# Router weights turned by TensorE, gates built from the mailbox bank, one-column roots with per-partition scalars, GpSimd adds head by head

## What was changed

Four edits, made together.

- **Router.** `~wcol` becomes the step `wcol` with the mailbox: PE turns one partition of `w_row` with eight transposes of one row into eight columns, and DVE copies the mailbox twice, 8 columns each. The eight products and the copy of line 2086 are gone from the step; the latter moves to the setup.
- **Gates.** ACT's copies of `mod0` and `mod1` and the step `~gates0` are gone. DVE reads the mailbox itself: for `mod0` a copy, an addition and three operations on 256 columns, for `mod1` those three alone. The mailbox is free when DVE is through.
- **Roots.** `rmsnorm` uses `rsqrt_column`: as many operations as before, but the Newton steps are `tensor_scalar` whose second column is a per-partition scalar. `rsqrt` of the layer norms stays.
- **Adds.** Each of POOL's 320 adds becomes two, one for each head, of half the columns; the second waits for the first.

The lists of steps become one shorter for each batch (63 to 62, 64 to 63), and the late list has one step with a mailbox more, so that nearly every side step lands in another slot, most of them one earlier.

```diff
@@ -127,11 +127,11 @@
-MOD0 = ["mod0", "~gates0"]
+MOD0 = ["mod0"]
...
-MOD_ATTN = ["~lnb_a", "~lnb_b", "lnb0", "lnb1", "w0", "w1", "~wcol", "~larger0", "~larger1", "nb", "~sel", "thr", "slots", "~pick", "gather", "idx",
+MOD_ATTN = ["~lnb_a", "~lnb_b", "lnb0", "lnb1", "w0", "w1", "wcol", "~larger0", "~larger1", "nb", "~sel", "thr", "slots", "~pick", "gather", "idx",
@@ -813,7 +813,9 @@
                     sv = p_sum[(2 * n + c) % 3][:, :, lo:]
-                    pool.tensor_tensor(sv, sv, ring0[SLOT[m]][:, :, 0:HALF - lo], ALU.add).then_inc(sem("added"), 1)
+                    pool.tensor_tensor(sv[:, 0, :], sv[:, 0, :], ring0[SLOT[m]][:, 0, 0:HALF - lo], ALU.add).then_inc(sem("added0"), 1)
+                    pool.wait_ge(sem("added0"), NA * n + ADDED[m])
+                    pool.tensor_tensor(sv[:, 1, :], sv[:, 1, :], ring0[SLOT[m]][:, 1, 0:HALF - lo], ALU.add).then_inc(sem("added"), 1)
@@ -1068,8 +1069,14 @@
                     yield f"w{c}"
-                for s in ("~wcol", "~larger0", "~larger1"):
-                    yield s
+                side_free(("wcol", b))
+                read_out(pe, ("w1", b))
+                for t in range(T):
+                    last = pe.transpose(side[:, t:t + 1], w_row[0:1, t * P:(t + 1) * P], eye[0:1, 0:1])
+                last.then_inc(sem("side_mm"), 1)
+                yield "wcol"
+                yield "~larger0"
+                yield "~larger1"
                 side_free(("nb", b))
@@ -1530,16 +1537,9 @@
             def mod0_side(b):
-                filled(act, ("mod0", b))
-                copy(mod0[b % 2][:, :, :].rearrange("p a d -> p (a d)"), side[:, :]).then_inc(sem("side_out"), 1)
                 yield "mod0"
-                yield "~gates0"
             def add1_side(m):
-                if m:
-                    act.wait_ge(sem("x_final"), T // 2 * m)
-                filled(act, ("mod1", m))
-                copy(mod1[:, :, :].rearrange("p a d -> p (a d)"), side[:, 0:2 * D]).then_inc(sem("side_out"), 1)
                 yield "mod1"
@@ -1877,6 +1877,7 @@
             link(dve.tensor_scalar(an, an, 3.1415925, -3.1415925, ALU.min, ALU.max))
+            link(dve.tensor_copy(extra[:, :, 1], const("row")))
             dve.memset(extra[:, :, 0:1], 0.0).then_inc(sem("setup_dve"), 1)
@@ -1892,6 +1893,17 @@
                     link(dve.scalar_tensor_tensor(dst, t_, 1.5, cur, ALU.add, ALU.mult))
+                    cur = dst
+
+            def rsqrt_column(dst, src, bits, t_):
+
+                link(dve.tensor_scalar(bits, src.bitcast(I32), 1, None, ALU.logical_shift_right))
+                link(dve.tensor_scalar(bits, bits, -1.0, RSQRT_MAGIC, ALU.mult, ALU.add))
+                cur = bits.bitcast(F32)
+                for _ in range(3):
+                    link(dve.tensor_scalar(t_, cur, cur, -0.5, ALU.mult, ALU.mult))
+                    link(dve.tensor_scalar(t_, t_, src, 1.5, ALU.mult, ALU.add))
+                    link(dve.tensor_scalar(dst, t_, cur, None, ALU.mult))
                     cur = dst
@@ -1923,13 +1935,11 @@
-            def gates(mod, g):
+            def gates(dst, g):
                 ga = tmp[:, 0:2 * D].rearrange("p (a d) -> p a d", a=2)
-                link(dve.scalar_tensor_tensor(ga, g, -1.0, g, ALU.mult, ALU.max))
-                link(dve.tensor_scalar(ga, ga, 0.25, None, ALU.max))
-                link(dve.tensor_scalar(g, g, 0.0, 2.0, ALU.is_ge, ALU.mult))
-                link(dve.tensor_scalar(g, g, -1.0, None, ALU.add))
-                link(tt(g, g, ga, ALU.mult))
+                link(dve.tensor_scalar(dst, g, 0.0, 0.5, ALU.is_ge, ALU.subtract))
+                link(dve.scalar_tensor_tensor(ga, dst, 4.0, g, ALU.mult, ALU.mult))
+                return dve.scalar_tensor_tensor(dst, ga, 0.5, dst, ALU.max, ALU.mult)
@@ -1973,23 +1983,28 @@
                 filled(dve, step)
-                dve.wait_ge(sem("gates0"), a + 1)
+                read_out(dve, ("mod0", a))
                 residual(xs3[a % 3], c, side[:, :], mod0[a % 2][:, 0, :]).then_inc(sem("side_out"), 1)
...
             def mod0_side(b):
+                m = mod0[b % 2]
+                filled(dve, ("mod0", b))
+                new = side[:, :].rearrange("p (a d) -> p a d", a=4)
+                link(dve.tensor_copy(m[:, 1, :], new[:, 1, :]))
+                link(dve.tensor_scalar(m[:, 2, :], new[:, 2, :], 1.0, None, ALU.add))
+                gates(m[:, 0::3, :], new[:, 0::3, :]).then_inc(sem("side_out"), 1)
+                read_out(dve, ("mod0", b))
                 yield "mod0"
-                read_out(dve, ("mod0", b))
-                m = mod0[b % 2]
-                gates(m, m[:, 0::3, :])
-                dve.tensor_scalar(m[:, 2, :], m[:, 2, :], 1.0, None, ALU.add).then_inc(sem("gates0"), 1)
-                yield "~gates0"
...
                 x = xs3[m % 3]
+                if m:
+                    dve.wait_ge(sem("x_final"), T // 2 * m)
+                filled(dve, ("mod1", m))
+                gates(mod1[:, :, :], side[:, 0:2 * D].rearrange("p (a d) -> p a d", a=2)).then_inc(sem("side_out"), 1)
+                read_out(dve, ("mod1", m))
                 yield "mod1"
-                read_out(dve, ("mod1", m))
-                gates(mod1, mod1[:, :, :])
                 yield "ctxT0"
@@ -2072,19 +2087,17 @@
                 filled(dve, ("lnb1", b))
-                dve.wait_ge(sem("gates0"), b + 1)
+                read_out(dve, ("mod0", b))
                 dve.wait_ge(sem("ln_b_h"), T * (b + 1))
...
                 yield "w1"
-                read_out(dve, ("w1", b))
-                for t in range(T):
-                    dve.scalar_tensor_tensor(ties[:, t, :], w_row[:, t * P:(t + 1) * P], 1.0, eye, ALU.mult, ALU.mult, accum_out=w_col[:, t:t + 1]).then_inc(sem("w_col"), 1)
-                dve.wait_ge(sem("w_col"), T * (b + 1))
-                link(dve.tensor_copy(extra[:, :, 0], w_col[:, :]))
-                link(dve.tensor_copy(extra[:, :, 1], const("row")))
-                yield "~wcol"
+                filled(dve, ("wcol", b))
+                link(dve.tensor_copy(extra[:, :, 0], side[:, 0:T]))
+                dve.tensor_copy(w_col[:, :], side[:, 0:T]).then_inc(sem("side_out"), 1)
+                read_out(dve, ("wcol", b))
+                yield "wcol"
                 if b:
@@ -2140,7 +2153,7 @@
                     link(dve.tensor_scalar(nvar[:, 0:1], nvar[:, 0:1], RMS_EPS, None, ALU.add))
-                    rsqrt(rstd[:, 0:1], nvar[:, 0:1], nbits[:, 0:1], ntmp[:, 0:1])
+                    rsqrt_column(rstd[:, 0:1], nvar[:, 0:1], nbits[:, 0:1], ntmp[:, 0:1])
                     dve.scalar_tensor_tensor(hn[:, :], src, rstd[:, 0:1], ln_rows[:, n, :], ALU.mult, ALU.mult).then_inc(sem("hn"), 1)
...
                 rmsnorm(xs[:, :], 0)

```

More of the change, by code:

```diff
@@ L490, in adaln_kernel @@
                  den_stored den_loaded inv_den inv_stored inv_loaded o_norm out_mm res_a
-                 ln_a_h ln_b_h ln_c_h ln_d_h gates0 w_col larger thr_part sel trig_rep pick mask_pick hn rot_s k_diag mask_sel sc_max sc_exp proc
+                 ln_a_h ln_b_h ln_c_h ln_d_h larger thr_part sel trig_rep pick mask_pick hn rot_s k_diag mask_sel sc_max sc_exp proc
                  split_h split_m split_l rope1 rest1
                  s1_mm row_max1 nmax_hl mrow1_mm mrow1 st1_mm expd1 pv1 o1_raw ctx_raw ctx1
-                 lg_sub lg_exp coef halved moe gated x_final
+                 lg_sub lg_exp coef added0 halved moe gated x_final
         """.split() + [f"scratch_{a}{part}" for a in "qk" for part in "hml"] + [f"stacks{g}" for g in range(NG)] + [f"x_in{n}" for n in range(3)]
@@ L1588, in mod_side @@
                     yield f"w{c}"
-                for s in MOD_ATTN[MOD_ATTN.index("~wcol"):MOD_ATTN.index("pickT0")]:
+                for s in MOD_ATTN[MOD_ATTN.index("wcol"):MOD_ATTN.index("pickT0")]:
                     yield s
@@ L1975, in add_out @@
                 filled(dve, step)
-                dve.wait_ge(sem("gates0"), a + 1)
+                read_out(dve, ("mod0", a))
                 residual(xs3[a % 3], c, side[:, :], mod0[a % 2][:, 0, :]).then_inc(sem("side_out"), 1)
             def mod0_side(b):
-                yield "mod0"
-                read_out(dve, ("mod0", b))
-                m = mod0[b % 2]
-                gates(m, m[:, 0::3, :])
-                dve.tensor_scalar(m[:, 2, :], m[:, 2, :], 1.0, None, ALU.add).then_inc(sem("gates0"), 1)
-                yield "~gates0"
+                m = mod0[b % 2]
[5 more added lines that the diff above has]
+                read_out(dve, ("mod0", b))
+                yield "mod0"
             def add1_side(m):
                 x = xs3[m % 3]
+                if m:
[3 more added lines that the diff above has]
+                read_out(dve, ("mod1", m))
                 yield "mod1"
-                read_out(dve, ("mod1", m))
-                gates(mod1, mod1[:, :, :])
                 yield "ctxT0"
```

## What the kernel has to compute

```python
x = L0_attn_x                                             # (4, 1024, 128)
mod = (_silu(L0_c) @ L0_wmod).reshape(L0_c.shape[0], 6, 1, -1)
ga = (2 * (ga >= 0) - 1) * jnp.maximum(jnp.abs(ga), 0.25)  # gb the same
x = x + ga * _L0_attn_ref(h, ...)      # causal, 16 heads of 64
x = x + gb * _L0_ffn_ref(h, ...)       # the router picks the 127 best of 1024 tokens
x = x + ga * _L1_attn_ref(h, ...)      # full, 16 heads of 8
x = x + gb * _L1_ffn_ref(h, ...)       # 2 of 8 experts a token
...
def rmsnorm(x, g):                     # in _L0_ffn_ref, twice
    return x * jax.lax.rsqrt(jnp.mean(x * x, -1, keepdims=True) + 1e-06) * g
weights = (x @ router_w)[..., 0] + router_b[0]            # one number a token
sel_mask = (weights > thr[:, None]).astype(x.dtype)
```

## The kernel as it stood

| what | value |
|---|---|
| median of three executions | 2725.14 us |
| the profiled execution, its own time | 2733.0 us |
| its span, first to last instruction | 2731.2 us |
| mean granted TensorE clock | 0.918 |
| busy: PE, DVE, ACT, POOL | 2183.8, 1627.4, 1276.4, 804.2 us |
| POOL's 320 adds of line 816 | 548.9 us |

### Profiler output for the unedited kernel

One profiled execution on the slowest core, in us unless ns is written; L12 is line 12 of the kernel. 1 busy time (PEld: TensorE's weight loads), 2 busy tenths in 40 slices (PEclk: granted clock), 3 DMA queues, 4 the chain that ended last, 5 costly groups with the idle time before them and its releaser, 6 DMA issues.

```text
span 2731.2 us, 39653 instructions
## 1 busy us (share of the span) xinstructions
PE 2183.8 (80%) x14753; PEld 896.9 (33%) x14757; DVE 1627.4 (60%) x2829; ACT 1276.4 (47%) x2289; POOL 804.2 (29%) x618
## 2 busy tenths in 40 slices
PE   3989998899777887889868778888877677667876
PEld 2434443444321133444312123344432222121112
DVE  3454446556678556555676745655576776487732
ACT  1433333343358743343347763233336466537873
POOL 0665563443500033443411103443343000001203
PEclk9999998999899998989989998898998898869999
DMA  3000001001110010000210000000021100110000
GB/s 79 15 23 15 20 23 35 23 27 35 35 42 14 1 30 12 15 19 27 66 40 20 12 4 27 19 15 27 12 65 38 47 1 16 59 34 3 5 3 8
DMA packets 81199, 69.14 MB, mean 25 GB/s; under 512 B 46672, under 2 KB 62800, under 8 KB 80496
## 3 DMA queue, kind: packets, MB, share of 16 engines
q1 hardware_dynamic: 81008, 66.60, 9.0%
HBM read 57.58 MB, written 8.98 MB: 24 GB/s over the span
## 4 chain that ended last, share of the span: by engine, by line
PE 61%; DVE 22%; ACT 9%; issue 6%; SPq 2%; DMA 1%; POOL 0%; ACTq 0%; POOLq 0%; DVEq 0%
PE banks L875 59%; DVE pmax L2342 5%; ACT ring L1765 3%; DVE part_max L1943 2%; ACT p_sum L1765 1%; ACT room L1572 1%; SPq L666 1%; DVE ntmp L1892 1%; PE banks L1014 1%; DVE ntmp L1847 1%; DVE pick L2083 1%; DVE rstd L1894 1%; DVE h L1911 1%; DVE room L2092 1%; DVE stats L1899 1%
## 5 line engine op out<-in xcount | busy, mean ns | idle before, releaser
L816 POOL TENSOR_TENSOR p_sum<-p_sum,ring 128x1024 f32<-128x1024 f32 (+3 forms) x320 | 548.9, 1715 | 810.5 <-PE banks L875 453.0
L2342 DVE TENSOR_REDUCE pmax<-banks 128x2 f32<-128x1024 f32 x512 | 610.5, 1222 | 187.9 <-PE banks L875 184.6
L1943 DVE TENSOR_REDUCE part_max<-banks 128x2 f32<-128x1024 f32 (+3 forms) x384 | 365.8, 958 | 336.7 <-PE banks L875 334.2
L875 PE MATMUL banks<-ring,v 128*9 128x512 f32 (+4 forms) x2816 | 565.5, 581 | 0.0
L875 PE MATMUL banks<-qT,kT 64*128 64x512 f32 (+4 forms) x2048 | 468.3, 521 | 100.1 <-DVE pmax L2342 52.4
L1765 ACT ACTIVATE ring<-banks 128x512 f32<-128x512 f32 x768 | 416.3, 596 | 144.7 <-PE banks L875 141.5
L1524 ACT ACTIVATE ring<-banks 128x1024 f32<-128x1024 f32 (+3 forms) x320 | 245.7, 768 | 473.9 <-PE banks L875 468.6
L875 PE MATMUL banks<-oT 64*128 64x512 bf16 x1024 | 185.2, 397 | 91.6 <-ACT ring L1765 41.7
L875 PEld LDWEIGHTS banks<-qT,kT 64*128 64x128 f32 (+1 forms) x2048 | 147.7, 169 | 325.0 <-issue 101.5
L875 PE MATMUL banks<-p_sum,v 128*9 128x512 f32 (+1 forms) x768 | 220.4, 644 | 31.9 <-DVE oT L1964 26.3
L847 POOL TENSOR_TENSOR room<-room 128x512 f32<-128x512 f32 x32 | 40.6, 1270 | 691.5 <-ACT room L1572 691.5
(11 more groups left out here) (270 smaller groups left out, 2624.7 us busy)
## 6 DMA issues: line engine op xcount, KB each, us to landing
inv_bc<-softmax_inverses SPq DMA_DIRECT2D x64, 256.0 KB, 4.0
w_qk<-in_L_attn_w_qkv SPq DMA_DIRECT2D x64, 64.0 KB, 2.1
low<-in_L_ffn_attention_mask SPq DMA_DIRECT2D x4, 1024.0 KB, 6.1
stage<-rope_constants SPq DMA_DIRECT2D x4, 1024.0 KB, 4.8
x_b<-in_L_attn_x SPq DMA_DIRECT2D x4, 512.0 KB, 4.6
w_v<-in_L_attn_w_qkv SPq DMA_DIRECT2D x32, 64.0 KB, 2.1
stage<-in_L_ffn_w SPq DMA_DIRECT2D x8, 256.0 KB, 6.2
out<-x_b SPq DMA_DIRECT2D x16, 128.0 KB, 1.8
```

What stands on the lines that cost most here:

```text
L816: pool.tensor_tensor(sv, sv, ring0[SLOT[m]][:, :, 0:HALF - lo], ALU.add).then_inc(sem("added"), 1)
L875: return pe.matmul(dst, lhsT, rhs, start=start, stop=stop)
L1943: dve.reduce_max(part_max[:, :, t, c], banks[MAX_PAIR[m]][:, :, 0:w], AX).then_inc(sem("row_max"), 1)
L2342: dve.reduce_max(pmax1[:, :, g, t, c], banks[(0, 3)[USE1[b]["max", m] % 2]][:, :, :], AX).then_inc(sem("row_max1"), 1)
```

## On the chip

The kernel now needs 2.9% less time.

The changed kernel took 2650.82 us (median of four executions, 2640.42 to 2652.64) against 2727.06 us (2724.52 to 2730.5): a ratio of 0.9712, 95% interval 0.9683 to 0.974, that is 71 to 86 us less. The profiled execution took 2649.56 us, its span is 2647.8 us, its mean granted clock 0.936 (0.918 before).

The account below looks back on a forecast made before the run. PE, with its standstills for DVE, was taken to set the end. Terms −18.4, −32.7, −3 and −6 sum to −60: 2673 us profiled, 2665 against the median, range 2645 to 2690, chance 0.62.

Parts of the forecast that it names:

- router: Router's step on DVE, turned on PE instead: stalls go and clock returns, −18.4 us, between −33 and −5.
- roots: One-column Newton operations with a per-partition scalar: stalls behind six chains shrink, −32.7 us, from −49 to +5.
- gates: DVE's gate operations reading the bank: shorter chain, some of it late again, −3 us, between −10 and +4.
- adds: POOL's adds split in two: remaining waits halve, −6 us, between −12 and +6, besides POOL's own cost.
- +4 for line 2097's products: Comparisons behind the router move one slot earlier into a busy POOL: +4 us, bounds nothing to 12.
- rival of the roots that go on waiting: One-column `tensor_scalar` waits for POOL too, so the roots' term becomes +5: 2703 us, chance 0.08.
- half as long now: Roots' two wide products (lines 2141, 2144) still wait for an add, but half as long; 26 of 33.4 us taken.
- the router's −33: Faster bound of the router's term, whose taken value was −18.4 us.
- the best case's 2640: All stalls go and the clock returns in full, router and roots at better ends: about 2640 us, chance 0.05.
- a sign of POOL as the bound: Plain pairs above 34 us and ACT's exponentials waiting for POOL would show POOL's rival, slower side, chance 0.06.
- Part of what is won is late again: Gates: DVE starts one slot earlier with layer norm's statistics right behind, so the term is only −3 us.
- The named signs: Batch 1's router pair falls from 60.1 to about 50 us, the one behind from 51.2 to about 44.

Follow-up runs that it names:

- only_slots: Kernel before with its old gates code, but the gates done in the slot of the step before, so side steps shift: 2682.85 us, ratio 0.9848.
- without_gates: Changed kernel with the gates of the kernel before, and so its old slots: 2674.59 us, ratio 0.9807.
- old_slots: Changed kernel with an empty step added, so its side steps stand in the slots of the kernel before: 2660.02 us, ratio 0.9763.

## Looking back

### Why the prediction was right, and where it was not

The worth of the parts, in us, from the ratios (a difference of two ratios is uncertain by 8 to 10 us, so the router's and the adds' last column are not told from nothing, and the slots' barely):

| part | predicted | alone | undone in the changed kernel |
|---|---|---|---|
| router | −18.4 | −18.0 | −6.3 |
| roots | −32.7 | −31.6 | −18.3 |
| gates, with slots | −3 | −54.5 | −25.9 |
| of these, the slots | no gain | −41.4 | −13.9 |
| adds | −6 | −36.8 | +1.9 |
| all | −60 | sum −140.9 | −78.5, sum −48.6 |

*Bound.* That PE's standing still for DVE sets the end, and that DVE's two-tensor operations wait for POOL's add, held throughout.

*Router and roots.* Both terms lie within the intervals of the edit alone. (The router's holds +4 for line 2097's products, which came with the slots and not with this edit; without it, −22.4 is still inside 13 to 23.) Between 0.16 and 0.23 us a Newton operation were named; it is 0.211 to 0.216 in every one of the 72. That refutes the rival of the roots that go on waiting. The Trainium skill ("SBUF — State Buffer", Who interferes with whom) lets an operation with at most one SBUF input outside the two-port modes run free of GpSimd; the Newton operations on one column agree (216 ns at most), and the eight-column copy above (2.25 us) falls on the other side of its rule, as in rows 4. The stalls behind router and roots went as named, with two exceptions in batch 0: 5.35 us left 2.70 (the comparisons), and 4.79 left 3.78, in which the wide product at the chain's end takes 1.71 us beside the normalisation. So "half as long now", said of that product, failed where POOL's operation is not an add. The one-column row of 0.154 us that the prediction has starting inside an add started inside a normalisation too. Two bounds don't follow from the terms beside them: the router's −33 (its better ends make −31.5), and the best case's 2640 (the better ends make 2634); neither decides anything here.

*Adds.* POOL's busy time rose by 67 us to 871, as said (865). Taking 0 on the path was nearly right: a plain pair lost 0.27 us, by a queue that the prediction did not name. POOL's cast of the next pair's keys stands behind an add. POOL in a plain pair, before and after:

```profile
307.73 2.35 POOL L816 TENSOR_TENSOR p_sum<-p_sum,ring 128x1024 f32<-128x1024 f32 x1 [4.88 <-PE banks L875]
310.03 1.17 POOL L804 CAST k_bf<-kT 128x512 bf16<-128x512 f32 x2
```

```profile
303.31 1.26 POOL L816 TENSOR_TENSOR p_sum<-p_sum,ring 128x512 f32<-128x512 f32 x1 [4.88 <-PE banks L877]
304.65 1.27 POOL L818 TENSOR_TENSOR p_sum<-p_sum,ring 128x512 f32<-128x512 f32 x1
305.87 1.17 POOL L804 CAST k_bf<-kT 128x512 bf16<-128x512 f32 x2
```

The cast starts 2.30 us behind the add's start before and 2.56 after, and PE's first scores that read these keys come 3.01 and 3.27 us behind it: PE waits for the cast, not ACT for a ring buffer. Not every pair pays: from the last product of the one before to its own last, the pair at 1088 us takes 41.08 us, and 41.07 with joined adds. By its 34.18 us the plain pair passed the 34 us that were a sign of POOL as the bound. The other half of that sign failed: in such a pair ACT's waits are for PE, and none is for POOL. −6 was the worth of the split on top of the other edits; it came out as nothing, inside the bounds of −12 to +6. Had the split been made alone, that term would have been far off: −36.8, which by the trace comes from batches 1 and 2.

*Gates and slots: the step that failed.* "Part of what is won is late again" and −3 took the edit for its code alone, and the code won 9.3 us, inside the bounds (−10), and 12.0 beside the other edits. The shift of the steps by one slot was charged only with costs: line 2097's products "move one slot earlier, into a POOL that is busy", +4, and the layer norm's chain "in batch 1's to a busier one". The products did get slower by (550 − 349) × 32 = 6.4 us of DVE's time, and a stall of 5.18 us stands behind them. But the same shift carried the router's products of batches 1 and 2 into the gap between POOL's runs of adds, and their first roots to a place where adds stand further apart (`only_slots`); this side was not costed at all. The shift is worth 41.4 us in the old code, and 13.9 us where router and roots no longer wait.

*Sum.* Without the gates' edit the other three came to 52.6 us (`without_gates`), against 18.4 + 32.7 + 6 = 57.1 forecast for them. The remaining 25.9, in place of 3, is why 78.5 came instead of 60. That the time still fell into the range of 2645 to 2690 is in part luck: the range had room for a term that was 22.9 us off. The parts alone add to 140.9: a stall can be taken away by another form, by a shorter add or by another slot, and the second remedy finds less to win.

*The named signs* came true: about 50 and 44 us for the two pairs (51.18 and 44.54). They did not prove the reason, though: the slots alone, with the old code, give 49.82 and 45.05. The sign that does is the duration of each instance.

What stays open is which steps make up the 13.9 us that the slots are still worth beside the other edits: the traces of `old_slots` and of the changed kernel differ by 1.1 us, and no stretch by over 5 us. A split of the normalisation was not tried.

### What to carry to other kernels

Where two engines exclude each other on some operations, three things won much of the same time here: a form that doesn't exclude, a shorter rival operation, and a place in the order where the rival is idle; cost them as alternatives, not as a sum. In an order written out by hand, dropping one step moves many others (here about half), so compare old and new place of every long step with what the rival engine does there, batch by batch, for gains as for losses. To separate code from place, keep an empty step.

### What had not been expected of the hardware

A `tensor_scalar` on one column with its second operand as a scalar of each partition takes 211 to 216 ns beside adds of 2.35 us, some 50 ns more than the two-tensor form where no add meets it (160 ns); with the adds in most batches, the two-tensor form has means of 557 and 714 ns. A form that is slower by itself is the faster one here; the prediction had estimated its price at 70 ns. And a single gap of 5.48 us in POOL's adds takes the whole wait from eight products whose form is left as it was: 285 ns at the median over batches 1 and 2, against 806.
